# Mixture-of-experts and attention block: down products of sorted tiles in three passes of rounded halves

## What was changed

The down products of the slot tiles are made like the up products: the turned gated tile and the down weights are each split into a rounded half and a rest, and three passes of matmuls replace one float32 matmul. ACT writes the rounded half of the turned tile and VectorE a new subtraction for the rest; the down weights are split in four pieces, three at the end of the dense head and one at the first slot step, the rest written over the weights themselves. The float32 weights that the dense tail uses are therefore loaded again, in three loads. To make room, the buffers of the gathered rows are given up: rows are gathered into the normalized tiles and an idle part of the gating buffer, with three places for block 1 and four for blocks 2 and 3. Block 1 is combined tile by tile, the front of block 3 starts two slot steps earlier, and the combine steps are set anew. In ACT's slot step the copy of the turned gated tile moves ahead of a front's late take and its two normalizations, which also swap.

```diff
 XS_RING, Y_RING, G_RING = 5, 3, 4
+G_USES = [7, 7, 6, 4]
+CUT_EARLY = {17: (5, 10), 18: (10, 16), 19: (0, 2)}
+CUT_LATE = (2, 5)
+CUTS = 4
 OFFSETS = 17
 HEAD, TAIL = 21, 11
-ROOT_AT = {1: 7, 2: 6}
+ROOT_AT = {1: 7, 2: 5}
 MOMENTS_AT = 45
-FIRST, SECOND, THIRD = 2, 13, 14
-COMBINE = {1: (47, 50, 54, 57), 2: (61, 64, 68, 71), 3: (3, 6, 8, 11)}
+FIRST, SECOND, THIRD = 2, 13, 12
+COMBINE_ONE = (45, 47, 49, 50, 52, 54, 56, 58)
+COMBINE = {2: (61, 65, 68, 71), 3: (3, 6, 8, 11)}
 H, DH = 16, 16
...
         xs_lo = sb("xs_lo", [P, 2, 2 * D], F32R)
-        silu = sb("silu", [P, 2, CHUNK], F32)
-        act_f = sb("act_f", [P, 2, CHUNK], F32)
-        act_t = sb("act_t", [P, 2, 2 * P], F32)
+        gated = sb("gated", [P, 4, CHUNK], F32)
+        act_t_hi = sb("act_t_hi", [P, 2, 2 * P], F32R)
+        act_t_lo = sb("act_t_lo", [P, 2, 2 * P], F32R)
         y = sb("y", [P, Y_RING, 2, D], F32)
...
             head_cut = head.enter_context(nc.sbuf_tensor(f"{name}_head_cut", [P, 2, half], F32R))
-        gathered = sb("gathered", [P, G_RING, TOP_K, D], F32)
+        w_down_hi = sb("w_down_hi", [P, E, D], F32R)
+        w_down_lo = w_down.bitcast(F32R)
+        places = [xn[:, i // 2, i % 2 * TOP_K:(i % 2 + 1) * TOP_K, :] for i in range(4)]
+        third_place = gated[:, 2:4, :].rearrange("p a (k d) -> p (a k) d", k=2)
         x_hi = [t[:, 0, :].rearrange("p (k t) -> p k t", k=KT) for t in (head_cut, tail_cut)]
...
             return f_ps[:, 2 * P:3 * P] if b else y_ps[:, 0, 0, 0:P]
+
+        def place_of(b, i):
+
+            if b == 1:
+                return i % 3, (places[0], places[1], third_place)[i % 3]
+            return i % 4, places[i % 4]
+
+        def gathers_at(b, i):
+
+            slot = place_of(b, i)[0]
+            before = [(c, j) for c in range(1, b + 1) for j in range(BT) if (c, j) <= (b, i)]
+            uses = len([1 for c, j in before if place_of(c, j)[0] == slot])
+            return 16 * TOP_K * (nth * G_USES[slot] + uses)
+
+        def combined_at(b, i):
+
+            if b == 1:
+                return TOP_K * (i + 1)
+            return TOP_K * ((b - 1) * BT + i // 2 * 2 + 2)
+
+        reload_parts = [(HEAD % E, 8), (8, 12), (12, 16)]
...
+            def reload_down(i):
+                if i == 0:
+                    sp.wait_ge(y_ready, N)
+                es = slice(*reload_parts[i])
+                sp.dma_start(w_down[:, es, :], w2[es].rearrange("e p d -> p e d")).then_inc(w_down_reloaded[i], 16)
+
             for n in range(XS_RING):
...
                     load_slots(n + XS_RING)
+                if n == N - 1:
+                    reload_down(0)
                 store_slots(n)
+            reload_down(1)
+            reload_down(2)
             if out is not None:
...
                     pool.wait_ge(y_stored[r], 16 * stores)
+                pool.wait_ge(scattered[3 if b > 1 else 2], 16 * BT * TOP_K * (nth + 1))
                 for i in range(BT):
-                    t = (b - 1) * BT + i
-                    if t >= G_RING:
-                        pool.wait_ge(combined, TOP_K * (t - G_RING + 1 + (t + 1) % 2))
+                    slot, place = place_of(b, i)
+                    if b == 1 and i >= 3:
+                        pool.wait_ge(combined, combined_at(1, i - 3))
+                    elif b == 2 and i < 4:
+                        pool.wait_ge(combined, combined_at(1, 6 + i % 2))
+                    elif b > 1:
+                        pool.wait_ge(combined, combined_at(b, i - 4) if i >= 4 else combined_at(b - 1, i + 4))
                     for k in range(TOP_K):
-                        pool.indirect_dma_start(gathered[:, t % G_RING, k, :], None, ys_dram[b],
+                        pool.indirect_dma_start(place[:, k, :], None, ys_dram[b],
                                                 bass.IndirectOffsetOnAxis(index[:, b, i, k:k + 1], 0),
                                                 bounds_check=SLOT_TILES * P - 1, oob_is_err=False
-                                                ).then_inc(row_gathered[t % G_RING], 16)
+                                                ).then_inc(row_gathered[slot], 16)
...
+            def cut_down(e, first, end):
+                if e == min(CUT_EARLY):
+                    act.wait_ge(w_lo_ready, WGROUPS)
+                act.wait_ge(o_ready, 2 * (e - 1))
+                act.activation(w_down_hi[:, first:end, :], w_down[:, first:end, :], ACT.Copy).then_inc(w_down_hi_ready, 1)
...
                     cut_weights(2 + e)
+                if e in CUT_EARLY:
+                    cut_down(e, *CUT_EARLY[e])
             for n in range(-2, N + 1):
...
                     cut_slots(n + 2)
+                if n == -2:
+                    cut_down(HEAD + 1, *CUT_LATE)
                 for b, o in slot_offsets(n):
...
                     gate(n + 1)
-                for b, o in slot_offsets(n):
-                    front_make(b, o)
-                    front_take(b, o, 1)
                 if 0 <= n < N:
                     copy_act(n)
+                for b, o in slot_offsets(n):
+                    front_take(b, o, 1)
+                    front_make(b, o)
                 if 0 <= n - 1 < N:
...
+            def combine_one(i):
+
+                for k in range(TOP_K):
+                    if k == 0:
+                        dve.wait_ge(row_gathered[place_of(1, i)[0]], gathers_at(1, i))
+                    else:
+                        dve.wait_ge(combined, TOP_K * i + k)
+                    x = x_res[:, BT + i, :]
+                    dve.scalar_tensor_tensor(x, place_of(1, i)[1][:, k, :], weight[:, 1, i, k:k + 1],
+                                             x, ALU.mult, ALU.add).then_inc(combined, 1)
+
             def combine(b, i, late):
...
                     for j in range(2):
-                        t = (b - 1) * BT + i + j
                         if k == 0:
-                            dve.wait_ge(row_gathered[t % G_RING], 16 * TOP_K * (nth * (BLOCKS - 1) * BT // G_RING + t // G_RING + 1))
+                            dve.wait_ge(row_gathered[place_of(b, i + j)[0]], gathers_at(b, i + j))
                         else:
...
                         x = x_res[:, b * BT + i + j, :]
-                        dve.scalar_tensor_tensor(x, gathered[:, t % G_RING, k, :], weight[:, b, i + j, k:k + 1],
+                        dve.scalar_tensor_tensor(x, place_of(b, i + j)[1][:, k, :], weight[:, b, i + j, k:k + 1],
                                                  x, ALU.mult, ALU.add).then_inc(combined, 1)
...
+            def cut_act(n):
+                dve.wait_ge(act_t_hi_ready, n + 1)
+                w = tiles_of(n) * P
+                dve.tensor_tensor(act_t_lo[:, n % 2, 0:w], at_ps[:, 0:w], act_t_hi[:, n % 2, 0:w].bitcast(F32),
+                                  ALU.subtract).then_inc(act_t_lo_ready, 1)
+
+            def cut_down(nth_cut, first, end):
+                dve.wait_ge(w_down_hi_ready, nth_cut)
+                dve.tensor_tensor(w_down_lo[:, first:end, :], w_down[:, first:end, :], w_down_hi[:, first:end, :].bitcast(F32),
+                                  ALU.subtract).then_inc(w_down_lo_ready, 1)
...
                     front(b, o)
+                if e in CUT_EARLY:
+                    cut_down(e - min(CUT_EARLY) + 1, *CUT_EARLY[e])
             add_dense(HEAD - 1, 0)
...
                     cut_slots(n + 2)
+                if n == -2:
+                    cut_down(CUTS, *CUT_LATE)
                 if 0 <= n + 1 < N:
                     gate(n + 1)
+                if 0 <= n < N:
+                    cut_act(n)
                 for b, o in slot_offsets(n):
                     front(b, o)
-                for b in (1, 2):
-                    for late in range(2):
-                        if n - late in COMBINE[b]:
-                            combine(b, 2 * COMBINE[b].index(n - late), late)
+                if n in COMBINE_ONE:
+                    combine_one(COMBINE_ONE.index(n))
+                for late in range(2):
+                    if n - late in COMBINE[2]:
+                        combine(2, 2 * COMBINE[2].index(n - late), late)
                 if n == MOMENTS_AT and chunk is not None:
...
                         pe.wait_ge(w_down_loaded[e // 4], 16)
+                    if k >= HEAD and e in [part[0] for part in reload_parts]:
+                        pe.wait_ge(w_down_reloaded[[part[0] for part in reload_parts].index(e)], 16)
                 if k >= 1:
...
                 if n >= 1:
-                    pe.wait_ge(act_t_ready, n)
+                    pe.wait_ge(act_t_lo_ready, n)
                 for j in range(tiles_of(n)):
-                    ins = pe.transpose(at_ps[:, j * P:(j + 1) * P], act_f[:, n % 2, j * INTER:(j + 1) * INTER], ident[:, :])
+                    at = (n % 2 * 2 + j) * P
+                    ins = pe.transpose(at_ps[:, j * P:(j + 1) * P], gated[:, 1, at:at + P], ident[:, :])
                 ins.then_inc(act_turned, 1)
...
             def down(n, of):
```

(8 more changed lines are left out.)

## The computation

```python
def ffn(hidden_states, gate_w, w1, w3, w2):            # 16 experts, top 4, inner size 128
    x = hidden_states.reshape(-1, h)
    probs = softmax(x @ gate_w.T)
    topk_w, topk_idx = top_k(probs, 4)
    topk_w = topk_w / sum(topk_w)
    scores = ...                                       # topk_w at its experts, zero elsewhere
    act = silu(einsum('th,ehi->tei', x, w1)) * einsum('th,ehi->tei', x, w3)
    expert_out = einsum('tei,eih->teh', act, w2)
    return einsum('teh,te->th', expert_out, scores)

x = x + 0.5 * ffn(layernorm(x))
x = x + attention(layernorm(x))                        # 16 heads of 16, causal
x = x + 0.5 * ffn(layernorm(x))
```

## Where the time went without the edit

| what | before |
|---|---|
| median of 3 runs (1524.08 to 1526.15) | 1525.04 us |
| the profiled execution's own time | 1526.97 us |
| its span in the profile | 1525.2 us |
| mean granted TensorE clock | 0.957 |
| PE busy | 1390.8 us (91%) |
| DVE busy | 1028.8 us (67%) |
| ACT busy | 771.0 us (51%) |
| POOL busy | 644.8 us (42%) |
| down products of slot tiles, PE (L1035) | x564, 147.3 us |

### One profiled run, no edit

How to read it: one execution, slowest core, us unless ns; L and a number is a source line. 1 busy time by engine, 2 the same in 40 slices (tenths; PEclk the granted TensorE clock), 3 DMA queues, 4 the chain that set the end, 5 groups by cost and what they waited for, 6 DMA issues and landing times. The chain is left out here.

```text
span 1525.2 us, 29538 instructions
## 1 busy us (share of the span) xinstructions
PE 1390.8 (91%) x9668; PEld 946.1 (62%) x9668; DVE 1028.8 (67%) x2784; ACT 771.0 (51%) x1317; POOL 644.8 (42%) x679
## 2 busy tenths in 40 slices
PE   4999999999968869999999999999688999999997
PEld 3777989898856613333333333333277789898986
DVE  5765646366788678888788788786157655454667
ACT  4413666555145514666566566567462145755530
POOL 3371443776735451232222232223234507167765
PEclk9999999999989958999999999999779999999999
DMA  7751667887337910542334343300032318588873
GB/s 255 244 202 58 198 205 221 268 262 225 97 83 174 240 44 2 71 57 43 43 44 64 47 60 43 43 2 2 17 109 75 113 48 257 166 259 261 273 231 111
DMA packets 159209, 198.91 MB, mean 130 GB/s; under 512 B 18180, under 2 KB 132440, under 8 KB 159064
## 3 DMA queue, kind: packets, MB, share of 16 engines
q1 hardware_dynamic: 140632, 146.67, 36.8%
q0 software_dynamic: 18432, 50.36, 10.6%
HBM read 105.21 MB, written 91.49 MB: 129 GB/s over the span
## 5 line engine op out<-in xcount | busy, mean ns | idle before, releaser
L1631 ACT ACTIVATE attn_prob<-attn_b_ps 128x1024 f32<-128x1024 f32 (+3 forms) x352 | 303.8, 870 | 208.5 <-PE attn_b_ps L1837 207.4
L506 POOL DMA_INDIRECT xs_dram<-ffn_xn,ffn_index x192 | 191.6, 998 | 239.1 <-DVE ffn_index L783 182.9
L1817 PE MATMUL attn_a_ps<-k_rows,q_rows 96*128 96x512 bf16 (+3 forms) x768 | 247.7, 351 | 25.0 <-DVEq L1669 8.7
L1682 DVE CUSTOM_DVE_ANT_0 attn_scored<-attn_a_ps,mask_wide 128x384 bf16<-128x384 f32 (+2 forms) x384 | 202.7, 556 | 43.8 <-PE attn_a_ps L1817 37.6
L1571 POOL TENSOR_SCALAR_AFFINE_SELECT attn_prob<-attn_prob 128x512 f32<-128x512 f32 x128 | 81.1, 634 | 352.4 <-ACT attn_prob L1631 350.3
L520 POOL DMA_INDIRECT ffn_gathered<-ys_dram,ffn_index x192 | 198.1, 1032 | 69.6 <-issue 56.1
L1687 DVE TENSOR_REDUCE attn_max_a<-attn_a_ps 128x1 f32<-128x512 f32 (+1 forms) x272 | 180.7, 688 | 30.8 <-PE attn_a_ps L1817 26.2
L1817 PEld LDWEIGHTS attn_a_ps<-k_rows,q_rows 96*128 96x128 bf16 x768 | 69.9, 98 | 192.3 <-DVE attn_max_a L1687 69.8
L1861 PE MATMUL attn_o_ps<-attn_prob,attn_v_now 128*17 128x256 f32 (+1 forms) x2560 | 189.0, 368 | 0.0
L1837 PE MATMUL attn_b_ps<-q_rows,k_rows 98*128 98x512 bf16 (+3 forms) x768 | 188.7, 334 | 0.3 <-ACT attn_prob L1631 0.3
L827 DVE TENSOR_TENSOR ffn_xs_lo<-ffn_xt_ps,ffn_xs_hi 128x512 fp32r<-128x512 f32 x144 | 97.6, 677 | 131.8 <-ACT ffn_xs_hi L597 130.9
(11 more groups left out here) (212 smaller groups left out, 2611.8 us busy)
## 6 DMA issues: line engine op xcount, KB each, us to landing
ffn_xs<-xs_dram SPq DMA_DIRECT2D x138, 256.0 KB, 3.8
ys_dram<-ffn_y SPq DMA_DIRECT2D x138, 256.0 KB
xs_dram<-ffn_y SPq DMA_DIRECT2D x16, 768.0 KB, 10.6
qk_parts<-proj_cut SPq DMA_DIRECT2D x32, 384.0 KB, 3.5
k_rows<-qk_parts SPq DMA_DIRECT2D x96, 128.0 KB, 4.7
q_rows<-qk_parts SPq DMA_DIRECT2D x96, 128.0 KB, 7.4
ffn_w_stage<-in_L_ffn_w_dram SPq DMA_DIRECT2D x64, 128.0 KB, 2.6
x_res<-in_L_attn_x_dram SPq DMA_DIRECT2D x4, 1024.0 KB, 8.4
```

The costliest lines, as they stand in the source:

```text
L506: pool.indirect_dma_start(xs_dram[(b + 1) % 2], bass.IndirectOffsetOnAxis(index[:, b, i, k:k + 1], 0), xn[:, b % 2, i, :], None, bounds_ch ...
L1631: act.activation(prob[PROB[kt]][:, h:h + heads, prob_at(kt, kt * P):prob_at(kt, S)], b_ps[:, slot, :].rearrange("p (h t) -> p h t", h=head ...
L1682: ins = dve.tensor_tensor_reduce(out=scored[:, bank, part], in0=a_ps[:, bank, part], in1=mask_wide[:, HALF - keys:HALF], scale=1.0, scalar ...
L1817: ins = pe.matmul(a_ps[:, bank, i * keys:end], q_rows[q][0:SROWS, h0 + i, qt * P:(qt + 1) * P], k_rows[q][0:SROWS, h0 + i, first:first + k ...
```

## Timing with the edit

Run time went up by 0.68%.

The changed kernel takes 1536.41 us (median of 5 runs, 1535.58 to 1537.36) against 1525.04 us for the kernel before beside it (5 runs, 1523.11 to 1528.88): a ratio of 1.0068, 95% interval 1.0043 to 1.0094. It is slower by about 10 us by the ratio, 11.4 us between the two medians. The profiled execution took 1535.6 us, its span is 1533.9 us, 8.7 us above the span before.

What follows compares the result with a forecast made beforehand. The prediction took TensorE to set the slot stage's pace: about 20.5 us saved at best, less 4 to 5, 2 and 1 us, put at about 13 to 16 us, giving 1510 us, range 1502 to 1518.

Steps and rivals of the forecast that it cites:

- the 7 to 8 us that were allowed: Costs set against the gain: VectorE's subtraction 4 to 5 us, cutting and reloading down weights 2 us, gathers 1 us.
- a shorter matmul there shortens the stage directly: Slot stage: TensorE, busy 13.00 of 13.00 us, sets the pace, so shorter down products save 0.15 us a pair.
- the 20.5 us that the prediction put on the matmuls: Down products of the slot tiles: 0.15 us saved a pair over 141 pairs, about 20.5 us at best.
- the first loss: Gathers in the slot stage: with fewer free places they may cost 1 us.
- The subtraction: VectorE's added 128x256 subtraction, 0.35 to 0.41 us a pair, delays the full steps placing rows: 4 to 5 us.
- the catching: Each of four fronts falls behind by 2 to 3 us; about half is absorbed by the pair TensorE has in hand.
- Splitting and reloading the weights: Cutting down weights in the dense head under TensorE, reloading behind two up products before the tail: 2 us for both.
- ACT's earlier copy: ACT's slot step: copying the turned tile earlier covers the new subtraction's latency and should save little itself.
- The way to the other side: VectorE and gather rings pace the slot stage: 0.3 us more a pair, about 42 us, 1550 us; slower: chance 0.07.

## Looking back

### Why the prediction was wrong

The forecast was 1510 us, a gain of 15 us; the change measured 1536.41 against 1525.04 us, a ratio of 1.0068 (1.0043 to 1.0094), about 10 us slower. Of the 25 us between the two, about 15 us are gain that the shorter matmuls did not give, some 8 us are costs beyond the 7 to 8 us that were allowed, and 2 us are the forecast's own sum.

**The step that failed: "a shorter matmul there shortens the stage directly".** It was read from a PE busy 13.00 of 13.00 us, from 240 to 253 us. That stretch is not late: it lies near the middle of a stage that runs from 153.2 to 372.5 us, at the point where a long stream of another engine begins. The matmuls did get shorter, by 0.14 us a slot step (2.94 to 2.80 us), as forecast. But from the placing of block 3, at about step 30 of 72, GpSimd issues 96 indirect row transfers at 1.30 us each, and in the kernel before it does so end to end: 125.1 us, from 247.45 to 372.60 us, while the last gated turn is at 372.47. TensorE and GpSimd ran side by side with hardly a gap, and the prediction saw one of them.

If that stream holds the rest of the stage, only the steps ahead of it can gain from faster matmuls: 30 steps at 0.14 us are 4.2 us a feed-forward, of which the scatter came 2.7 and 2.9 us earlier. The three passes with ACT's new order and nothing else measured 0.9966 (0.9948 to 0.9983), 5 us, in place of the 20.5 us that the prediction put on the matmuls; beside the stream, from 250 to 370 us, TensorE's idle time grew from 4.0 to 7.5 us, as VectorE, which works in order, waited longer for gathered rows. Taking 16 of the 32 gathers of block 1 away on top of that gave 0.9921 (0.9896 to 0.9946), and the idle time went back to 4.6 us: of the 15 us that were missing, 7 us came back with half of one block's gathers gone, so the row transfers held back a good part of the gain. What held the rest was not tried, and whether the transfers did it by GpSimd's issuing or in part by the bytes that they move was not tried apart.

The Trainium skill's "Perfetto Trace Analysis", § Optimizing DMA Performance, counts it as one way of being DMA-bound that the issuing engine's sequencer track is solid with DMA slices. This trace agrees with that in the main: the issues fill 1.0 us of each 1.30 us, with 0.30 us of issue between them and no more than 0.3 us of other waits in 96 of them.

**The main cause of the slowdown: the new gather places break that stream.** Built up step by step, the passes with the new order measured 0.9966; with the new places, combine tables and earlier front of block 3 as well, 1.0014 (0.9983 to 1.0045); with the weights split and reloaded too, 1.0041 (1.0019 to 1.0064); and with the subtraction, which is the whole change, 1.0068. So 5 us were gained, and 7, 4 and 4 us lost. The prediction allowed 1 us for the first loss. By the intervals it is 2 to 13 us; the other two are clear of zero only together (2 to 14 us). The gaps show how the places do it. With three places for block 1, shared with blocks 2 and 3, the first gather of block 2 may not start before tile 6 of block 1 is combined, in slot step 56; GpSimd took 6.3 us from one issue to the next there in place of 1.30 and waited about 13 us in all in the first feed-forward, and the 96 transfers took 136.0 and 130.1 us in place of 125.1 and 125.6. With the places but without the subtraction and the split, the earlier front started the stream 4 us sooner than the passes alone, and the gaps spent more than that: the last gather of block 2 came 3.3 and 0.9 us later after the first gated turn. The places were not tried apart from the combine tables and the earlier front.

**The subtraction** was forecast at 4 to 5 us for both feed-forwards, half of VectorE's delay being caught. VectorE's full step grew as forecast, from 3.10 to 3.42 us. Added to the passes with the old gathers the subtraction cost 0.0052, 8 us (3 to 13 by the intervals), with the scatter of block 3 5.4 and 4.8 us later; taken out of the whole change it saved 4 us, not parted from zero. So the size may have been right or too low. What the trace does not bear out is the catching: it lies ahead of the stream, since VectorE makes the places that the stream waits for, and two fronts in a slot stage, at the 2 to 3 us that the forecast gave each of them, make about what the scatter moved.

**Splitting and reloading the weights** was allowed 2 us. The split showed as 1.0 and 0.8 us at the first slot steps. The reload runs beside the last gather of block 2, which without the subtraction then took 6.2 and 7.1 us from its issue to VectorE's resuming, against 3.6 and 3.9 us with no reload. The times put split and reload together at 4 us, not parted from zero; the single traces show more, 11.7 us over both feed-forwards, so the share of this term stays open.

**ACT's earlier copy** was said to save little: alone it measured 1.0002 (0.9979 to 1.0025).

**The sums.** The forecast's own terms, 20.5 us less 4 to 5, 2 and 1 us, leave 12.5 to 13.5 us and not the 13 to 16 us from which 1510 us was taken. The way to the other side that the prediction named, VectorE and the gather rings becoming the pace, came nearest to what happened. It was put at 1550 us, though its own 42 us on top of the kernel before would be 1567 us, and it was taken for a limit that the change would bring; by the runs told here, the row transfers already held back the later part of the stage.

### What to carry to other kernels

A full PE does not mean that PE alone sets the pace: look for an engine whose idle time ends in its own issue and in nothing else, add count times pitch over the stage (96 x 1.30 us here), and compare it with the time that is left in the stage before pricing a faster matmul. Where two engines end together, as here (372.47 and 372.60 us), a saving on one is worth little more than what lies ahead of the other's stream, and a delay of what starts that stream counts. Buffers given up by a gather ring are paid in gaps of the stream that fills them; price them by the combine that frees each place, step by step.

### What the hardware showed beside that

TensorE's clock fell inside the slot stage of the changed kernel, which the kernel before never showed there. After idle times of 0.86 and 1.38 us the next ten matmuls started every 0.21 us in place of 0.12, the lower of the two clock levels (1.2 instead of 2.4 GHz); the granted clock of these 6 us was 0.72 of the full one. PE's timeline after, 300 to 312 us, and the granted clock of 306 to 312 us:

```profile
306.73 0.66 PE L1088 MATMUL ffn_xt_ps<-ident,ffn_xs 128*128 128x128 f32 x4 [0.86 <-DMA ffn_xs<-xs_dram]
308.76 0.58 PE L206 MATMUL ffn_gu_ps<-ffn_w_hi,ffn_xs_hi 128*128 x1 [1.38 <-DVE ffn_xs_lo L898]
309.14 0.41 PE L207 MATMUL ffn_gu_ps<-ffn_w_hi,ffn_xs_lo 128*128 x1
309.35 0.41 PE L208 MATMUL ffn_gu_ps<-ffn_w_lo,ffn_xs_hi 128*128 x1
...
```

```profile
306.00:312.00 6.00, 3.89 (x20) 3.66 (x21) 3.57 (x13) 1.37 (x3) 3.99 (x4) 0.72 0.87 267
```

It happened three times in the two slot stages, at about 1 us each by that pitch, and once in the first tail, where a group of dense down products (eight records) took 3.33 us instead of 1.89. Not every such wait did it: the kernel before waited 1.96 us once for its slot loads and went on at full clock.
